# A CIN kernel on one core: layer 0's leftover rows as one matmul pass, with a new order of units on VectorE, TensorE and ScalarE

### What does this kernel compute?

```python
def _cin(x, Ws, bs):
    B, F, D = x.shape                     # 2048, 32, 32
    h = x
    directs = []
    n_layers = len(Ws)
    for i, (W, b) in enumerate(zip(Ws, bs)):
        O = W.shape[0]                    # 128, 128, 1
        H = h.shape[1]                    # 32, 64, 64
        z = jnp.einsum('bhd,bmd,ohm->bod', h, x, W.reshape(O, H, F))
        z = jax.nn.relu(z + b[None, :, None])
        if i < n_layers - 1:
            half = O // 2
            h, direct = (z[:, :half, :], z[:, half:, :])
        else:
            direct = z
        directs.append(direct)
    out = jnp.concatenate(directs, axis=1)
    return jnp.sum(out, axis=-1)
```

### What was edited?

The two tiles `pairA` (chunks 0 and 1 of a slab) and `pairB` (chunks 2 and 3) take the place of `prod16r`. Each holds, in 32-row quarters, the rounded products of its two chunks twice, then zeros or the remainder as the layout asks, and the weights `w16c` hold the rounded weights against the one and their remainder against the other, so that one matmul does what two did. `pairA` is rounded and corrected as `prod16r` was; `pairB` is filled by three more copies of ScalarE per slab, and its zero quarter once at the start. The loads of `xa` and `xb` become eight of 64 KB per slab in place of four of 128 KB. The order of the units changes on TensorE (A P C Q B, layer 0, R S D), on VectorE (A P B Q C R D S, each remainder of A, B and C after the following large product, and the sums and layer 2's product in between) and on ScalarE (the copy of x and the output of layer 0 after unit C, the rounding of the pairs one chunk earlier), and GpSimd makes the pairs' remainder after unit R instead of ahead of it. The diff, cut to its core:

```diff
--- before.py
+++ after.py
@@ -67,7 +67,8 @@
         xa = sb("xa", [P, C])
         xb = sb("xb", [P, C])
         prod16 = sb("prod16", [P, C])
-        prod16r = sb("prod16r", [P, C], F32R)
+        pairA = sb("pairA", [P, C], F32R)
+        pairB = sb("pairB", [P, C], F32R)
         WDBL = 3 * F * (2 * F + 1)
         prod1flat = sb("prod1", [P, -(-WDBL // P) * P])
         prod1 = prod1flat[:, 0:NPROD * C].rearrange("p (t n) -> p t n", n=C)
@@ -86,15 +87,13 @@
         dflat = direct[:, :, :].rearrange("p k n -> p (k n)")
         w0rot = dflat[:, 0:(F // 2 + 1) * F].rearrange("p (r i) -> p r i", i=F)
         w16flat = dflat[:, (F // 2 + 1) * F:(F // 2 + 1) * F + BUFS * (P + 1)]
-        w16 = w16flat.rearrange("p (k s) -> p k s", s=P + 1)
         w1rot = sums[:, 0:2 * F * F].rearrange("p (a r i) -> p a r i", a=2, i=F)
         outT = prod1flat[:, 0:CB * (O + 1)].rearrange("p (j o) -> p j o", o=O + 1)
 
         w1T32 = xlo[:, BUFS - 1, :, :].rearrange("p t n -> p (t n)").rearrange("p (t o) -> p t o", o=O)
 
         w0T = sb("w0T", [P, T0, O])
-        w16h = sb("w16h", [P, BUFS, O], F32R)
-        w16l = sb("w16l", [P, BUFS, O], F32R)
+        w16c = sb("w16c", [P, BUFS, O], F32R)
         w1Th = sb("w1Th", [P, 2 * NT, O], F32R)
         w1Tl = sb("w1Tl", [P, 2 * NT, O], F32R)
         w2s = sb("w2s", [P, 2 * F])
@@ -138,7 +137,9 @@
         s_p0 = sem("prod0_ready")
         s_p16 = sem("prod16_ready")
         s_h16 = sem("prod16_high_ready")
-        s_l16 = sem("prod16_low_ready")
+        s_l16 = sem("pairA_ready")
+        s_b16 = sem("pairB_ready")
+        s_bz = sem("pairB_cleared")
         s_z0 = sem("z0_done")
         s_r0 = sem("layer0_out_ready")
         s_ha = sem("ha_ready")
@@ -225,10 +226,11 @@
                     sp.dma_start(hbs[dst:dst + rows, :], direct[H + src:H + src + rows, k, :]).then_inc(s_hbs, 16)
 
             def load_pairs(g):
-                for dst, row in ((xa, 0), (xb, G)):
-                    src = xc[bass.ds(BUFS * g, BUFS), row:row + G, :].rearrange("k i n -> i k n")
-                    for half in range(2):
-                        sp.dma_start(dst[P // 2 * half:P // 2 * half + P // 2, :], src).then_inc(s_x16, 16)
+                for q, pair in enumerate((0, 0, 0, 1)):
+                    for dst, row in ((xa, 0), (xb, G)):
+                        c = BUFS * g + 2 * pair
+                        src = xc[c:c + 2, row:row + G, :].rearrange("k i n -> i k n")
+                        sp.dma_start(dst[Q * q:Q * q + Q, :], src).then_inc(s_x16, 16)
 
             def load_xq(i, s):
                 for k in range(BUFS):
@@ -243,11 +245,11 @@
             def step(g, s, k):
                 i = SLABS * g + s
                 c = BUFS * i + k
+                if 1 <= c < NC - 1:
+                    spread_hb(c + 1, (k + 1) % BUFS)
                 if c + 3 < NC:
                     sp.wait_ge(s_xps, c + 3)
                     load_x4(c + 3)
-                if 1 <= c < NC - 1:
-                    spread_hb(c + 1, (k + 1) % BUFS)
                 if c + 7 < NC:
                     sp.wait_ge(s_rows, 16 * (c + 7 - BUFS) + 16)
                     if c + 8 < NC:
@@ -263,7 +265,7 @@
                     sp.wait_ge(s_p16, i + 1)
                     load_pairs(i + 1)
                 if c == 0:
-                    sp.wait_ge(s_used["S"], 1)
+                    sp.wait_ge(s_used["D"], 1)
                     sp.wait_ge(s_wl, 2)
                     load_lo(BUFS - 1, BUFS - 1)
                 if c + BUFS < NC:
@@ -327,13 +329,15 @@
                 nc.gpsimd.memset(qsel[Q * q:Q * q + Q, q:q + 1], 1.0).then_inc(s_cst, 1)
 
             def product16(g):
-                pool.wait_ge(s_x16, 64 * (g + 1))
+                pool.wait_ge(s_x16, 128 * (g + 1))
+                if g >= 1:
+                    pool.wait_ge(s_b16, g)
                 nc.gpsimd.tensor_tensor(prod16[:, :], xa[:, :], xb[:, :], ALU.mult).then_inc(s_p16, 1)
 
             def low16(g):
                 pool.wait_ge(s_h16, g + 1)
                 half = slice(P // 2, P)
-                nc.gpsimd.tensor_tensor(prod16r[half, :], prod16[half, :], prod16r[half, :].bitcast(F32),
+                nc.gpsimd.tensor_tensor(pairA[half, :], prod16[half, :], pairA[half, :].bitcast(F32),
                                         ALU.subtract).then_inc(s_l16, 1)
 
             def low(n, c):
@@ -344,18 +348,18 @@
             def step(g, s, k):
                 i = SLABS * g + s
                 c = BUFS * i + k
-                pairs = k == 2 and (i + 1 < NS)
+                pairs = k == 1 and (i + 1 < NS)
                 if pairs:
                     product16(i + 1)
                 if c == 0:
                     return
                 low("P", c)
                 low("Q", c)
+                low("R", c)
                 if pairs:
-                    pool.wait_ge(s_lo["Q"], c)
+                    pool.wait_ge(s_lo["R"], c)
                     low16(i + 1)
                     pool.wait_ge(s_l16, i + 2)
-                low("R", c)
                 low("S", c)
 
             pool.wait_ge(s_cst, 6)
@@ -394,6 +398,7 @@
                     mm = nc.tensor.transpose(z1[g % 2][:, P * j:P * j + P],
                                              w1rot[:, ab, 4 * t:4 * t + 4, :].rearrange("o r i -> o (r i)"), ident[:])
                 mm.then_inc(s_tr, 1)
+
             def layer0(c, k, i):
                 if c >= 1:
                     pe.wait_ge(s_r0, c)
@@ -403,9 +408,14 @@
                 pe.wait_ge(s_p0, c + 1)
                 for t in range(T0):
                     nc.tensor.matmul(z0[:, :], w0T[:, t, :], prod0[:, t, :], start=(t == 0), stop=False)
-                pe.wait_ge(s_l16, i + 1)
-                nc.tensor.matmul(z0[:, :], w16h[:, k, :], prod16r[:, :], start=False, stop=False)
-                nc.tensor.matmul(z0[:, :], w16l[:, k, :], prod16r[:, :], start=False, stop=True).then_inc(s_z0, 1)
+                if k < 2:
+                    pe.wait_ge(s_l16, i + 1)
+                else:
+                    pe.wait_ge(s_b16, i + 1)
+                if c == 2:
+                    pe.wait_ge(s_bz, 1)
+                pair = pairA if k < 2 else pairB
+                nc.tensor.matmul(z0[:, :], w16c[:, k, :], pair[:, :], start=False, stop=True).then_inc(s_z0, 1)
 
             def unit32(n, first=False, last=False):
                 if n in "ABCD":
@@ -457,8 +467,8 @@
                     unit32("B")
                     unit32("R")
                     unit32("C")
-                    unit32("D")
-                    unit32("S", last=True)
+                    unit32("S")
+                    unit32("D", last=True)
                     layer0(2, 2, 0)
                     return
                 if c >= 2:
@@ -466,19 +476,19 @@
                 if c == 1:
                     pe.wait_ge(s_wl, 2)
                 unit("A", c, k, first=True)
+                unit("P", c, k)
                 unit("C", c, k)
+                if k == 0 and later:
+                    layer2_u(i - 1, g if s else g - 1, (s - 1) % SLABS)
+                unit("Q", c, k)
+                unit("B", c, k)
                 if k == 1 and s == 0 and later:
                     layer2_sum(g - 1)
-                unit("B", c, k)
-                unit("Q", c, k)
-                if k == 0 and later:
-                    layer2_u(i - 1, g if s else g - 1, (s - 1) % SLABS)
-                unit("P", c, k)
                 if c + 2 < NC:
                     layer0(c + 2, (k + 2) % BUFS, i + (k + 2) // BUFS)
                 unit("R", c, k)
-                unit("D", c, k)
-                unit("S", c, k, last=True)
+                unit("S", c, k)
+                unit("D", c, k, last=True)
 
             layer0(0, 0, 0)
             pe.wait_ge(s_trc, 2 + GROUPS)
@@ -520,7 +530,7 @@
             def copy_ha(c, k):
                 act.wait_ge(s_r0, c + 1)
                 if c >= 1:
-                    act.wait_ge(s_dp, 4 * c - 2)
+                    act.wait_ge(s_p1["Q"], c)
                 for half in range(2):
                     last = nc.scalar.copy(h1[0][H * half:H * half + H, :], direct[H:O, k, :])
                 last.then_inc(s_ha, 1)
@@ -528,6 +538,7 @@
             def copy_hb(c):
                 if c >= 1:
                     act.wait_ge(s_p1["S"], c)
+                    act.wait_ge(s_dp, 4 * c)
                 if c >= 2:
                     act.wait_ge(s_hbs, 48 * (c - 1))
                     nc.scalar.copy(h1[1][:, :], hbs[:, :]).then_inc(s_hb, 1)
@@ -540,11 +551,21 @@
             def round16(g):
                 act.wait_ge(s_p16, g + 1)
                 if g >= 1:
-                    act.wait_ge(s_z0, g * BUFS)
-                nc.scalar.copy(prod16r[:, :], prod16[:, :]).then_inc(s_h16, 1)
+                    act.wait_ge(s_z0, g * BUFS - 2)
+                nc.scalar.copy(pairA[:, :], prod16[:, :]).then_inc(s_h16, 1)
+
+            def second16(g, q):
+                if q == 0:
```

(72 more changed lines are left out.)

### What does the profiler show before the change?

How to read it: one execution, slowest core, us unless ns; L and a number is a source line. 1 busy time by engine, 2 the same in 40 slices (tenths; PEclk the granted TensorE clock), 3 DMA queues, 4 the chain that set the end, 5 groups by cost and what they waited for, 6 DMA issues and landing times.

```text
span 1996.2 us, 24759 instructions
## 1 busy us (share of the span) xinstructions
PE 1957.6 (98%) x7640; PEld 1404.4 (70%) x7640; DVE 1897.5 (95%) x1848; ACT 1573.7 (79%) x1969; POOL 1851.1 (93%) x584
## 2 busy tenths in 40 slices
PE   6899999999999999999999999999999999999997
PEld 3577777777777777777777777777777777777775
DVE  7899999999999999999999999999999999999996
ACT  4787878887887887888878888778877887888784
POOL 1899999999999999999999999999999999999996
PEclk9999999999999999999999999999999999999999
DMA  8998988898888889888888888888898898889861
GB/s 191 228 199 191 202 196 189 193 204 195 193 195 194 192 200 203 192 188 198 200 188 200 199 192 193 196 201 191 192 201 189 197 202 197 189 188 205 189 157 34
DMA packets 285828, 381.36 MB, mean 191 GB/s; under 512 B 107456, under 2 KB 107456, under 8 KB 285440
## 3 DMA queue, kind: packets, MB, share of 16 engines
q1 hardware_dynamic: 284784, 378.19, 84.8%
q10 hardware_dynamic: 912, 1.59, 0.2%
HBM read 345.53 MB, written 17.84 MB: 182 GB/s over the span
## 4 chain that ended last, share of the span: by engine, by line
PE 95%; SPq 1%; DMA 1%; DVE 1%; POOL 1%; ACT 1%; issue 0%; ACTq 0%; DVEq 0%; POOLq 0%
PE z L428 69%; PE z L405 21%; PE uz L439 2%; PE z L408 1%; PE z L407 1%; POOL prodl L341 1%; PE uz L445 0%; DMA hbs<-direct 0%; DMA x_chunks<-in_r_x_dram 0%; SPq L216 0%; SPq L212 0%; DMA h<-in_L_rec_W_dram 0%; DVE prod L635 0%; POOL prod16r L336 0%; PE z L394 0%
## 5 line engine op out<-in xcount | busy, mean ns | idle before, releaser
L341 POOL TENSOR_TENSOR prodl<-prod,prodh 128x2048 fp32r<-128x2048 f32 x508 | 1768.5, 3519 | 105.2 <-ACT prodh L507 102.7
L507 ACT CAST prodh<-prod 128x2048 fp32r<-128x2048 f32 x508 | 750.7, 1478 | 144.8 <-PE z L428 88.7
L428 PE MATMUL z<-prodh,w1Th 128*128 128x512 f32 x2032 | 797.1, 392 | 7.6 <-DVE prodl L688 4.9
L428 PE MATMUL z<-prodh,w1Tl 128*128 128x512 f32 x2032 | 791.3, 389 | 0.0
L428 PE MATMUL z<-prodl,w1Th 128*128 128x512 f32 x2032 | 791.3, 389 | 0.0
L428 PEld LDWEIGHTS z<-prodh,w1Th 128*128 128x128 f32 x2032 | 381.8, 188 | 119.4 <-issue 31.0
L405 PE MATMUL z<-prod,w0T 128*128 128x512 f32 x1024 | 460.2, 592 | 3.8 <-DVE prod L662 3.8
L428 PEld LDWEIGHTS z<-prodh,w1Tl 128*128 128x128 f32 x2032 | 381.9, 188 | 80.8
L428 PEld LDWEIGHTS z<-prodl,w1Th 128*128 128x128 f32 x2032 | 382.0, 188 | 78.6
L688 DVE TENSOR_TENSOR prodl<-dp,prodh 128x512 fp32r<-128x512 f32 x508 | 348.2, 685 | 51.3 <-ACT prodh L512 43.8
L512 ACT CAST prodh<-dp 128x512 fp32r<-128x512 f32 x508 | 297.7, 586 | 105.1 <-DVE dp L683 101.9
(11 more groups left out here) (66 smaller groups left out, 769.3 us busy)
## 6 DMA issues: line engine op xcount, KB each, us to landing
xlo<-x_chunks SPq DMA_DIRECT2D x512, 256.0 KB, 7.0
xhi<-x_chunks SPq DMA_DIRECT2D x512, 256.0 KB, 4.5
x<-x_chunks SPq DMA_DIRECT2D x512, 64.0 KB, 5.5
hbs<-direct SPq DMA_DIRECT2D x252, 64.0 KB, 2.1
hbs<-direct SPq DMA_DIRECT2D x126, 128.0 KB, 2.3
x_chunks<-in_r_x_dram SPq DMA_DIRECT2D x132, 64.0 KB, 2.4
xa<-x_chunks SPq DMA_DIRECT2D x64, 128.0 KB, 5.2
xb<-x_chunks SPq DMA_DIRECT2D x64, 128.0 KB, 5.0
```

Source lines behind the costliest of these rows:

```text
L341: nc.gpsimd.tensor_tensor(prodl[:, tiles(n), :], prod1[:, tiles(n), :], prodh[:, tiles(n), :].bitcast(F32), ALU.subtract).then_inc(s_lo[n], 1)
L428: mm = nc.tensor.matmul(z, w, p, start=first and t == FIRST[n] and m == 0, stop=last and t == FIRST[n] + COUNT[n] - 1 and m == len(passes) ...
L507: nc.scalar.copy(prodh[:, tiles(n), :], prod1[:, tiles(n), :]).then_inc(s_hi[n], 1)
```

### How fast was the old version?

| | us |
|---|---|
| time, median of 3 runs | 1999.64 (1997.86 to 1999.96) |
| time of the profiled execution | 1998.25 |
| its span | 1996.2 |
| TensorE busy | 1957.6 (98%) |
| VectorE busy | 1897.5 (95%) |
| GpSimd busy | 1851.1 (93%) |
| ScalarE busy | 1573.7 (79%) |
| mean granted TensorE clock | 0.997 of full speed |

### Did it help?

The kernel now needs 2.9% more time.

The changed kernel took 2057.15 us (median of 4, 2052.18 to 2062.4) against 1998.97 us before: a ratio of 1.029 (95% interval 1.027 to 1.032), 58 us slower. The prediction was 1972 us.

What follows compares the result with a forecast made beforehand. The prediction took TensorE to bound the kernel: 1999.6 us less 30.7 for the removed passes plus 3 for new waits and a longer start gives 1972 us, range 1967 to 1985.

Steps and rivals of the forecast that it cites:

- The value of the pass: On TensorE, each removed second pass of the leftover rows costs 0.24 us; 128 of them save 30.7 us.
- That VectorE and GpSimd can follow: VectorE's 388.25 us and GpSimd's 383.96 us of work were to fit when 400 us became about 394.
- such a fall: On VectorE, the new order takes away most of the waits for ScalarE's casts, 43.8 us in the run.
- The step that failed: GpSimd gets a wait for the pairs' rounding ahead of unit S, some 1 us per slab, about 2 us to spare.
- The 3 us set aside for the start and new waits: Allowance over the whole kernel: 3 us in all for new waits and a slightly longer start.
- The rival way to be slower: A late ScalarE copy holds back VectorE 1.3 us in each of 32 slabs, 43 us: 2012 us; slower had chance 0.05.

### Why was the prediction wrong?

**The main cause.** The forecast was 1972 us and the changed kernel took 2057.15. The change makes GpSimd multiply the pairs (the leftover rows of the next slab, from `xa` and `xb`) at the head of the second chunk of a slab instead of the third, while their loads go out 5.5 us later in the chunk than before. GpSimd then stands still at the head of the second chunk, for 4.0 us per slab and 120.2 us in all behind the first two products. It has 58.15 us of work per slab, and TensorE needs only 59.8 us (the slab when nothing holds it up), so less than 2 us of waiting can be hidden. The slab goes from 60.67 to 62.67 us. Moving that one product behind two of GpSimd's remainders in the same chunk, with all else of the change kept, took the kernel from 2057.15 to 1971.55 us. Issuing the pair loads 2 us earlier, with the product left in place, took it to 1989.91 us.

The wait is one link of a closed loop, which the chain of waits of the changed kernel shows (start, length, what; shorter links left out), from one pair product to the next:

```profile
1002.49 1.30 POOL prod L335
1003.78 8.57 POOL prodl L345 x3
...
1016.74 7.00 POOL prodl L345 x2
...
1023.79 5.73 PE z L438 x24
1029.52 3.43 PE z L410 x8
...
1033.18 4.79 PE z L438 x21
...
1038.05 0.60 ACT prodh L522
...
1042.16 2.19 DVE prod L703
...
1048.82 0.70 ACT direct L528
1049.53 0.52 SPq L226
...
1061.31 2.46 DMA xb<-x_chunks
...
1063.84 1.30 POOL prod L335
```

The late product makes the remainders late, these TensorE, this ScalarE's cast and VectorE, these the output of layer 0. Only then does the queue start on 20 issues, 11.8 us long (1049.53 to 1061.31), which stand ahead of the last pair load, and this load lands 2.46 us later and releases the next late product. So no engine is full and yet the time is fixed. Every link can then have a share in it; of ScalarE's, leaving out two of its three added copies and making the third later saved 15.7 us.

**The value of the pass was nearly right.** The prediction took 0.24 us for each of the 128 passes removed, 30.7 us, as TensorE was full. Adding one pass per chunk back to the kernel with the later product cost 27.4 us, 0.21 us each, or 3.3 us less. The steady slab shortened by 60.67 - 59.77 = 0.90 us, or 0.225 us per chunk.

**That VectorE and GpSimd can follow was right as a matter of work, and wrong for the kernel as changed.** In the kernel with the later product VectorE was busy for 393.91 of 400 us and GpSimd for 390.68, and TensorE for all 400. VectorE waited only 8.0 us for ScalarE's casts of its one-tile products, against 43.8 us before the change. The prediction expected such a fall from a large product being placed between each product and its remainder; with the same order and the leftover pass made twice the wait was 27.8 us, so the order is not all of it. In the kernel as changed the same wait was 86.6 us, with this very order, so it came with the loop.

**The step that failed** was the one on GpSimd. The prediction gave it one new wait, for the rounding of the pairs, of about 1 us per slab with 2 us to spare. That wait hardly exists, 1.1 us once in the run, and its own numbers left 1.5 us to spare (394 - 384 = 10 us in 6.6 slabs), near the 1.6 us that the runs give. The wait that matters was put at nothing, without a reason: the wait for the pair loads, which came to 4.0 us per slab. The diff moves the product one chunk earlier, about 15 us, which is all the slack that the loads had. The trace of the kernel before held the numbers. Its pair loads were issued by 1020.36 us and took 4.6 to 6.6 us to land, so they were there at about 1025 us; the product ran at 1040.04 us, and its new place was at 1024.5 us, where GpSimd came to wait 1.69 us for ScalarE. That leaves nothing for four more issues of 0.62 us and for x loads put ahead of them in the queue.

**The 3 us set aside for the start and new waits** fell short too. The second product now stands ahead of GpSimd's very first remainder, which began at 61.29 us instead of 50.84; TensorE's longest wait for a remainder is 12.0 us, against 1.3 us with the product moved behind two remainders. The spans of these two kernels differ by 90.5 us, of which 28 slabs make 28 x 2.90 = 81.2; so some 9 us of the loss lie outside them, at the start and the end, and part of these are the same 2.9 us in the other slabs. How much the start alone costs was not separated; in the kernel before, the early product alone delayed the first remainder in the same way (59.19 us) and cost 4 us with the steady slab unchanged. With the product moved the kernel took 1971.55 us, next to the forecast of 1972. That is in part luck: the pass was put 3.3 us too high, and almost nothing of the 3 us was needed.

**The rival way to be slower**, a late copy on ScalarE that holds back VectorE by 1.3 us in each of 32 slabs for 2012 us, named the wrong engine. With the copies all in place and only the product moved, the kernel took 1971.55 us. (Its sum is a little off: 32 x 1.3 is 41.6 us and not 43, which gives 2010.5 us.)

**Which part of the change makes the loads late.** Counted from VectorE's first product of the chunk it is 2.5 us for the four added issues, 2.0 us for the x loads put behind the queue's wait for layer 0's output, and 1.0 us for layer 0's output; this is read from the two traces. With the early product alone the kernel before took 2002.34 us, with eight transfers besides 2008.33 us, against 1998.16 and 1998.78 us without either on the same two chips. The other two parts were not put back one by one, so how the rest of the loss is shared between them is not shown.

The Trainium skill, in DMA: Bandwidth & Descriptors, Rules for kernel authors, advises to issue a transfer early and wait for it late, and to use one transfer instead of two to disjoint halves of the partitions. The runs agree: the same product 5 us later in its chunk took 85.6 us off, and eight transfers for four cost 6.0 us in the kernel before with the early product.

### What carries over to other kernels?

When a diff moves the use of loaded data to an earlier place, take the landing time of the load and the new time of its use from the trace before, both from one mark, and count every transfer that stands ahead in the issuing queue; idle time of zero ahead of the old use says nothing of how much slack there is. An engine that has 58 of a period's 60 us to work cannot hide a wait of 4 us, so look first for new waits on the nearly full engines, at the exact place in their order. If after a change no engine is full and the chain goes round through all of them, find the link that is pure waiting and move that one, before blaming the engine whose waits grew most.

### What did the runs show of the hardware that was not expected?

Issuing is no small part of a transfer here. In the run of issues ahead of the last pair load of the changed kernel an issue takes 0.42 to 0.59 us, mostly with some 0.04 us between, and 20 in a row make 11.8 us, while that last load lands 2.46 us after its issue began. The Trainium skill, in DMA: Bandwidth & Descriptors, Issuing engines are not separate DMA queues, calls the issuing engine's time usually small relative to the DMA itself. Here one issue of 0.59 us is a quarter of the 2.46 us of its 64 KB load, and the 20 ahead of it are nearly five times as long; for these loads the measurement decides.

In the changed kernel, where TensorE pauses, its records are also a little longer: the 2032 passes with high weights and high products took 397 ns each, at a mean granted clock of 0.989 of full speed, and 392 ns with the product moved, at 0.997. Whether the clock makes the difference, and what share of the time it has, was not measured.
